# DRAM layouts in which a transfer's successive packets are neighbours, in a two-layer convolution kernel

## The chip, the cores and the metric

The kernel runs on one core of a Trainium2 chip. The metric is device time in microseconds, the median of the runs of one kernel; lower is better. All figures of the kernel before come from its timed runs and from one profiled execution.

The engines are named as the profile names them: PE is TensorE's matmul (PEld its weight loads), DVE is VectorE, ACT is ScalarE, POOL is GpSimd, SP is SyncE, whose sequencer (SPq) here issues every transfer. A packet is one row of one transfer, as the profile counts them; 16 DMA engines move them, and one queue, q1, carries all transfers of the program.

## What is computed

Sixteen images of 64 channels, 128 by 128, go through two residual layers. Both begin with a group norm over 32 groups.

```python
x = x + _L0_conv_ref(_gn(x), L0_conv_gates)          # 4x4 convolution, weights synthesized from gates
x = x + _L1_conv_ref(_gn(x), w_in, fft_w, w1, w3, w5, w_out)

def _L1_conv_ref(x, w_in, fft_w, w1, w3, w5, w_out):
    x = _conv(x, w_in, 0, 1)                          # 64 -> 192 channels, 1x1
    # per 16x16 patch: rfft2, times fft_w, irfft2     -> x
    x1 = _conv(x, w1, 0, c)                           # depthwise 1x1, 3x3, 5x5
    x3 = _conv(x, w3, 1, c)
    x5 = _conv(x, w5, 2, c)
    g = jax.nn.gelu(x1, approximate=False)
    out = _conv(jnp.concatenate([g * x3, g * x5, x1], axis=1), w_out, 0, 1)
    return out
```

## The kernel before

Three stages run one after the other, with a barrier between them. `stage0` synthesizes the weights of the first layer and writes zeros into the borders of a DRAM buffer. `stage1` is layer 0, image by image. `stage2` is layer 1; it takes more than seven tenths of the time.

**What lies in DRAM.** `xs` holds the result of stage 1 (float32, channel by channel, an image's row 512 bytes). `Y1` holds the filtered hidden plane in 16 tiles of 32 rows of 33 (float16), each value as a high and a low part, so 32 planes for each of 192 channels, a plane's row Y1W elements apart. `Gd` holds the two gated planes per channel, again high and low, GW elements each. `Y1` and `Gd` have room for four images (RING). The profile drops digits of names, so Y1 reads Y.

**Stage 1.** For each image SP loads the image twice (`load_img`, two transfers; `load_raw`, four), in rows of 512 bytes, and `post` (L370) stores the result to `xs` in two transfers of 4,096 rows of 512 bytes. The next image's `load_img` into that buffer waits until the store has landed.

**Stage 2.** A body handles one image in 16 halves H of nine units v each. In it four pieces of work are interleaved: the depthwise convolution of image n (`align` L1149 and `conv` L1164 on PE, `gelu`, `product`, then the split into high and low parts on ACT and POOL); the front of image n+1 (norm, 1x1 convolution and patch filter, `expand` L1123, `inverse` L1133); and the projection of image n-1 (`project`, L1179 and L1183), 48 steps t of ten matmuls each, placed by the table STEP_AT, three or four to a half from H = 1. The first image's body has no projection, bodies 1 to 14 are a loop and alike, the last body has no front, and after it the projection of the last image stands alone.

**SP's order.** SP issues every transfer in program order; a wait in front of one holds up all behind it. In a loop body it issues 24 loads of `ct` (`tiles`, L738: 128 rows of 4,496 bytes), 48 stores of `gs` (`gates_store`, L744: 128 of 4,360 bytes), six Y stores (`y_store`, L729: two transfers each, together 4,096 rows of 528 bytes), 48 pairs of operand loads (`operands`: `gt` L757, 128 rows of 4,360 bytes, and `yt` L759, 128 rows of 2,112 bytes), four loads `xin` of the next image (`x_load`, L722: two transfers of 64 rows of 8,192 bytes), and four loads `res` (`residual_in`, L766) and four stores `out` (`residual_out`, L773), each in two transfers of 1,024 rows of 512 bytes. The operands have three buffers, one for each k = t mod 3, so the pair of step t+3 is issued when step t has been computed. The first three pairs of an image are issued at H = 0 (third of its three sub-steps), after a Y store in the second.

**Which rows follow each other.** In `gt` the eight rows of a group are 512 * GW elements (1.1 MB) apart, in `yt` two rows 431,616 bytes apart alternate with a step of one plane, in `ct` four rows are neighbours and then comes a jump of 863,232 bytes, in `xin` the rows of successive partitions are 65,536 bytes apart.

## Time and profile before

| | us |
|---|---|
| median of 3 timed runs | 10016.69 (10013.4, 10016.69, 11151.87) |
| profiled execution, its own time | 9997.92 |
| its span, first to last instruction | 9995.8 |
| PE busy | 8258.1 (83%) |
| DVE busy | 5332.2 (53%) |
| ACT busy | 3765.6 (38%) |
| POOL busy | 3657.0 (37%) |
| transfers of q1 | 1507712 packets, 1904.62 MB, 82.9% of 16 engines' span |

Busy shares are means over three stages with different limits, so a stage is read for itself. The share of the DMA engines is the sum of the packets' own times over 16 engines; packets can overlap, so that it can pass 100%. The granted clock is a share of TensorE's full 2.4 GHz; its other level here is 0.5. A line that says who waited gives the time that an engine stood still before an instruction, and what came last for it.

### The profile page before, as it was taken

What the parts mean: (1) busy time and instruction counts of PE and PEld (TensorE: products, weight loads), DVE (VectorE), ACT (ScalarE), POOL (GpSimd) and SP (SyncE); (2) the same over time, 40 slices, a digit from 0 to 9 for tenths busy, and PEclk for the clock granted to TensorE, in tenths of its full rate; (3) what the DMA queues carried; (4) which work ended last, traced back from release to release, by engine and by line L of the source; (5) the groups of instructions that cost most, each with busy time, mean ns of one, the idle gap of its engine ahead of it and who ended that gap; (6) DMA issues with size and microseconds to landing.
All of it is one profiled execution on the core that took longest, in us unless ns stands there. A gap on an engine that the chain in (4) does not pass through costs nothing.

```text
span 9995.8 us, 191789 instructions
## 1 busy us (share of the span) xinstructions
PE 8258.1 (83%) x68304; PEld 4608.4 (46%) x68304; DVE 5332.2 (53%) x7025; ACT 3765.6 (38%) x5412; POOL 3657.0 (37%) x2637
## 2 busy tenths in 40 slices
PE   1999999995587879788888879788888889788895
PEld 0444444442454545455454545454554545454441
DVE  2222222221476667566666667575666667575651
ACT  0110111110254445444444445444444545444440
POOL 2211222220244444444444444444444444444430
PEclk5999999997699999999999999899999999999995
DMA  9455555552257999999999999999999999999999
GB/s 84 68 101 101 96 87 88 88 94 51 51 145 183 239 230 250 230 240 236 237 236 233 240 231 247 232 239 229 238 242 230 239 234 246 233 239 232 235 287 226
DMA packets 1508589, 1916.01 MB, mean 192 GB/s; under 512 B 105408, under 2 KB 1155136, under 8 KB 1499392
## 3 DMA queue, kind: packets, MB, share of 16 engines
q1 hardware_dynamic: 1507712, 1904.62, 82.9%
q8 instruction: 514, 8.42, 0.4%
q14 instruction: 363, 2.97, 0.1%
HBM read 1130.35 MB, written 774.05 MB: 191 GB/s over the span
## 4 chain that ended last, share of the span: by engine, by line
issue 40%; POOL 24%; PE 5%; DMA 2%; DVE 2%; ACT 1%; SPq 1%; POOLq 0%; DVEq 0%; ACTq 0%
POOL gs L853 14%; POOL y L848 7%; POOL xn L842 3%; DMA yt<-Y 2%; PE dw L1164 2%; PE front L1123 1%; DVE cw L987 1%; SPq L757 1%; PE front L1133 1%; PE pd L1183 0%; DVE f L1016 0%; PE pd L1179 0%; DVE g L1038 0%; PE mid L1149 0%; DMA xin<-xs 0%
## 5 line engine op out<-in xcount | busy, mean ns | idle before, releaser
L1164 PE MATMUL dw<-ct,cw 128*128 128x363 f16 x18432 | 3292.1, 327 | 0.0
L853 POOL TENSOR_TENSOR gs<-g,gs 128x1090 f16<-128x1090 f32 x768 | 1822.9, 2374 | 2858.2 <-ACT gs L929 2858.2
L1164 PEld LDWEIGHTS dw<-ct,cw 128*128 128x128 f16 x18432 | 1704.9, 100 | 1384.2 <-issue 519.4
L554 PE MATMUL psC<-xn,c_Wc 128*128 (+1 forms) x9216 | 2042.0, 384 | 132.5 <-DVE img L493 88.9
L1038 DVE TENSOR_TENSOR g<-dw,g 128x363 f32<-128x363 f32 x2304 | 1200.6, 529 | 871.4 <-PE dw L1164 779.2
L923 ACT ACTIVATE g<-mid,c_w1g 128x363 f32<-128x363 f32 x2304 | 1175.2, 557 | 1171.5 <-PE mid L1149 1116.0
L848 POOL TENSOR_TENSOR y<-unfolded,y 128x512 f16<-128x512 f32 x768 | 1035.0, 1371 | 1252.6 <-ACT y L917 1252.6
L554 PEld LDWEIGHTS psC<-xn,c_Wc 128*128 128x128 f16 x9216 | 902.4, 98 | 1260.6 <-issue 132.5
L929 ACT ACTIVATE gs<-g 128x1090 f16<-128x1090 f32 x768 | 852.7, 1110 | 1352.0 <-DVE g L1038 1351.8
L987 DVE TENSOR_TENSOR cw<-c_tabs,c_cmask 128x1024 f16<-128x1024 f16 x768 | 1294.6, 1686 | 0.0
L1179 PE MATMUL pd<-yt,c_W 128*64 128x512 f16 x3072 | 530.8, 428 | 608.0 <-DMA yt<-Y 599.6
L493 DVE TENSOR_TENSOR img<-psC,img 128x512 f32<-128x512 f32 x256 | 176.7, 690 | 1578.8 <-PE psC L554 1302.7
L401 POOL TENSOR_TENSOR xn<-raw,xn 128x2064 f16<-128x2064 f32 x64 | 254.7, 3980 | 1649.3 <-ACT xn L434 1645.5
L1123 PE MATMUL front<-c_Win,xn 128*128 128x128 f16 x9216 | 605.6, 224 | 274.3 <-DVE unfolded L1030 248.2
L1023 DVE TENSOR_TENSOR fx<-f,fx 128x1024 f16<-128x1024 f32 x384 | 652.7, 1700 | 214.5 <-ACT fx L906 212.2
L1133 PE MATMUL front<-c_Bi,fx 128*128 128x128 f16 x9216 | 624.1, 228 | 159.9 <-DVE fx L1023 159.8
L421 ACT ACTIVATE sd<-tmp 128x1 f32<-128x1 f32 x32 | 6.5, 203 | 1960.2 <-DVE tmp L471 1960.2
L1123 PEld LDWEIGHTS front<-c_Win,xn 128*128 128x128 f16 x9216 | 543.8, 100 | 409.1 <-DVE unfolded L1030 361.1
L1183 PE MATMUL pd<-gt,c_Wg 128*64 128x512 f16 x4608 | 699.6, 414 | 0.0
L1133 PEld LDWEIGHTS front<-c_Bi,fx 128*128 128x128 f16 x9216 | 577.3, 103 | 227.4 <-DVE fx L1023 199.8
L1149 PE MATMUL mid<-ct,c_sel 32*32 32x363 f16 x9216 | 587.2, 331 | 77.2 <-ACT g L923 76.7
L1016 DVE TENSOR_TENSOR f<-front,c_wf 128x512 f32<-128x512 f32 x768 | 492.5, 682 | 261.2 <-PE front L1123 261.1
(98 smaller groups left out, 5576.5 us busy)
## 6 DMA issues: line engine op xcount, KB each, us to landing
Gd<-gs SPq DMA_DIRECT2D x768, 545.0 KB, 6.5
gt<-Gd SPq DMA_DIRECT2D x768, 545.0 KB, 9.2
ct<-Y SPq DMA_DIRECT2D x384, 562.0 KB, 9.3
Y<-y SPq DMA_DIRECT2D x192, 1056.0 KB, 16.8
yt<-Y SPq DMA_DIRECT2D x768, 264.0 KB, 9.1
img<-in_x SPq DMA_DIRECT2D x32, 2048.0 KB, 24.5
raw<-in_x SPq DMA_DIRECT2D x64, 1024.0 KB, 18.1
xs<-img SPq DMA_DIRECT2D x32, 2048.0 KB, 18.9
```

The source lines that it names most:

```text
L554: last = nc.tensor.matmul(psC[:, p, :], a["Wc"][:, wi, si * 4 + kw, :], view(xn[b][:], di * (RP + 2) * FR_W + (c * 4 + si) * FR_W + kw, [[ ...
L848: last = nc.gpsimd.tensor_tensor(placed(s, 1, e), unfolded(e), placed(s, 0, e), ALU.subtract)
L853: nc.gpsimd.tensor_tensor(gs[S % 3][:, 1], g[S % 2][:], gs[S % 3][:, 0], ALU.subtract).then_inc(glo, 1)
L923: nc.scalar.activation(g[S % 2][:, b * NB:b * NB + NB], mid[:, (S * SUB + b) % 2, 0:NB], ACT.Gelu, scale=a["w1g"][:, S:S + 1]).then_inc(gl, 1)
L929: nc.scalar.activation(gs[S % 3][:, 0], g[S % 2][:], ACT.Copy).then_inc(ghi, 1)
L987: nc.vector.tensor_tensor(view(cw[S % 3][:], 0, [[128, 8], [4, 32], [1, 4]]), view(a["tabs"][:], S * 256, [[32, 8], [1, 32], [0, 4]]), vie ...
L1023: nc.vector.tensor_tensor(fx[:, 1], f32[:], fx[:, 0], ALU.subtract).then_inc(ready, 1)
L1038: nc.vector.tensor_tensor(g[S % 2][:, at], dw[:, b, 0:NB], g[S % 2][:, at], ALU.mult).then_inc(gate, 1)
L1123: last = nc.tensor.matmul(front[:, r, pw * 128:(pw + 1) * 128], view(xn[:], patch(di, s) + (pw * 2 + r) * 128, [[1, 128]]), a["Win"][:, wi ...
L1133: last = nc.tensor.matmul(view(front[:, mh, :], pw * 4, [[16, 32], [1, 4]]), fx[:, di, mh, pw * 128:(pw + 1) * 128], a["Bi"][:, wi, mh, :] ...
L1164: last = nc.tensor.matmul(dw[:, b, 0:NB], cw[S % 3][:, wi, q, :], view(ct[G % 3][:], s * Y1W + b * NB + (q // 2) * TP + q % 2, [[1, NB]]), ...
L1183: last = nc.tensor.matmul(pd[C * h:C * h + C, :], a["Wg"][:, wi, k, :], view(gt[k][:], di * GW + 16 * h * TP + at, [[TP, 16], [1, 32]]), s ...
```

## The change

The shapes of the computation and its order on PE, DVE, ACT and POOL stay as they are; two elementwise operations on `gs` get 14 elements more per row (1,104 for 1,090). What moves is where things lie in DRAM, and with it the shape of the transfers:

- `Y1` becomes tile, group of eight channels, then 16 rows (four channel pairs, high and low, two channels). A row is 2,304 bytes. `ct` reads 16 rows that are neighbours, as eight packets of 4,608 bytes, `yt` 128 neighbouring rows. The Y store becomes eight transfers of 512 rows of 528 bytes, each from every other partition (`every_other`), whose successive rows are one tile apart, 884,736 bytes.
- `Gd` becomes block of 64 channels, tile, 128 rows of 4,416 bytes. `gt` reads 128 rows without a gap. A `gs` store writes eight every-other rows in each of 16 tiles.
- `xs` is ordered by half image, channel, row modulo 4, and each channel's half gets 256 bytes of padding. `post` is eight transfers of 1,024 rows of 512 bytes (as many rows as before). `res` reads one row of 8,192 bytes per partition in one transfer; `xin` reads four pieces of 2,048 bytes per partition in one transfer.
- `out` is written as one block of 1 MB per store, 8,192 bytes per partition, in one transfer; the host puts the order right afterwards.
- The order of partitions in `ct`, `yt` and `gt` changes, so masks, tables and weights are permuted on the host to match.
- In stage 0 the second strip of zeros per row of Y1 is 62 elements wide instead of 34; the number of rows is the same.

The diff, without the parts that only permute masks and tables and the same edits of semaphore counts elsewhere:

```diff
-Y1W = 1124
+Y1W = 1152
 GN_ = 33 * TP
-GW = 1090
+GW = 1104
...
-Y1N = HID * 32 * Y1W
+Y1G = 16 * Y1W
+Y1P = NG * Y1G
+Y1N = 16 * Y1P
+GDR = 2 * GW
+XP = 64 * HW + 64
+XIM = P * XP
...
+def every_other(ap, off, dims, p0):
+
+    step = ap.ap[0][0]
+    return bass.AP(tensor=ap.tensor, offset=ap.offset + p0 * step + off, ap=[[2 * step, C // 2]] + [list(d) for d in dims])
...
-                for off in (0, Y1W - 34):
-                    sp.dma_start(dram(a["Y1"], par * Y1N + off, [[Y1W * rows, 64], [Y1W, rows], [1, 34]]),
-                                 view(zero[:], 0, [[34, rows], [1, 34]], 64)).then_inc(zst, 16)
+                for off, wide in ((0, 34), (1090, Y1W - 1090)):
+                    sp.dma_start(dram(a["Y1"], par * Y1N + off, [[Y1W * rows, 64], [Y1W, rows], [1, wide]]),
+                                 view(zero[:], 0, [[34, rows], [1, wide]], 64)).then_inc(zst, 16)
...
-                    sp.dma_start(dram(xs, n * IM + par * HW, [[HW * HW, C], [2 * HW, RP], [1, HW]]),
-                                 view(img[b][:], 0, [[HW, RP], [1, HW]], C, C * par)).then_inc(img_out[b], 16)
+                    for h in range(2):
+                        for odd in range(2):
+                            sp.dma_start(dram(xs, n * XIM + h * C * XP + (2 * odd + par) * 16 * HW, [[XP, C], [HW, 16], [1, HW]]),
+                                         view(img[b][:], (32 * h + odd) * HW, [[2 * HW, 16], [1, HW]], C, C * par)).then_inc(img_out[b], 16)
...
-                for h in range(2):
-                    sp.dma_start(view(xin[:], 0, [[HW, 16], [1, HW]], C, C * h),
-                                 image_rows(a["xs"], n, h, 16 * qq, 16, 1)).then_inc(x_in, 16)
+                sp.dma_start(view(xin[:], 0, [[4 * HW, 4], [1, 4 * HW]]),
+                             dram(a["xs"], n * XIM + qq * 4 * HW, [[XP, P], [16 * HW, 4], [1, 4 * HW]])).then_inc(x_in, 16)
...
             def y_store(n, k, half):
                 sp.wait_ge(ylo, filt_no(n, k + 1, 4 * half + 4))
                 sp.sem_inc(issued, 1)
                 for h in range(2):
-                    sp.dma_start(dram(a["Y1"], (n % RING) * Y1N + k * C * Y1W + 1 + (16 * h + 8 * half + 1) * TP,
-                                      [[Y1W, C], [HID * Y1W, 32], [1, HALF // 2]]),
-                                 view(y[:], half * (HALF // 2), [[HALF, 32], [1, HALF // 2]], C, C * h)).then_inc(y_out[half], 16)
+                    for s in range(2):
+                        for part in range(2):
+                            sp.dma_start(dram(a["Y1"], (n % RING) * Y1N + k * 8 * Y1G + (2 * part + s) * Y1W + 1 + (16 * h + 8 * half + 1) * TP,
+                                              [[4 * Y1W, 32], [Y1P, 16], [1, HALF // 2]]),
+                                         every_other(y[:], part * HALF + half * (HALF // 2), [[2 * HALF, 16], [1, HALF // 2]],
+                                                     C * h + s)).then_inc(y_out[half], 16)
...
-                    sp.wait_ge(y_out[half], (n * KC + G // 8 + 1) * 32)
+                    sp.wait_ge(y_out[half], (n * KC + G // 8 + 1) * 128)
                 sp.sem_inc(issued, 1)
-                sp.dma_start(ct[G % 3][:], dram(a["Y1"], (n % RING) * Y1N + G * 8 * Y1W,
-                                                [[HID * Y1W, 32], [2 * Y1W, 4], [1, 2 * Y1W]])).then_inc(c_in[G % 3], 16)
+                sp.dma_start(ct[G % 3][:], dram(a["Y1"], (n % RING) * Y1N + G * Y1G,
+                                                [[Y1P, 16], [2 * Y1W, 8], [1, 2 * Y1W]])).then_inc(c_in[G % 3], 16)
...
-                sp.dma_start(dram(a["Gd"], (n % RING) * GDN + (S // 2) * P * 4 * GW + (S % 2) * 2 * GW, [[4 * GW, P], [1, 2 * GW]]),
+                G = S // 2
+                sp.dma_start(dram(a["Gd"], (n % RING) * GDN + G // 8 * 16 * P * GDR + (G % 8 * 16 + S % 2) * GDR,
+                                  [[P * GDR, 16], [2 * GDR, 8], [1, GDR]]),
                              gs[S % 3][:]).then_inc(g_out[S % 3], 16)
...
-                sp.dma_start(gt[k][:], dram(a["Gd"], (n % RING) * GDN + k * P * 32 * GW + at * 32 * GW,
-                                            [[2 * GW, 16], [512 * GW, 8], [1, 2 * GW]])).then_inc(d_in[k], 16)
-                sp.dma_start(yt[k][:], dram(a["Y1"], (n % RING) * Y1N + at * 2 * HID * Y1W + k * C * Y1W + 1 + TP,
-                                            [[Y1W, C], [HID * Y1W, 2], [1, 32 * TP]])).then_inc(d_in[k], 16)
+                sp.dma_start(gt[k][:], dram(a["Gd"], (n % RING) * GDN + (k * 16 + at) * P * GDR,
+                                            [[8 * GDR, 16], [GDR, 8], [1, GDR]])).then_inc(d_in[k], 16)
+                sp.dma_start(yt[k][:], dram(a["Y1"], (n % RING) * Y1N + at * Y1P + k * 8 * Y1G + 1 + TP,
+                                            [[8 * Y1W, 16], [Y1W, 8], [1, 32 * TP]])).then_inc(d_in[k], 16)
 
             def residual_in(n, i):
-                sp.wait_ge(r_out, (n * 4 + i - 1) * 32 + OPEN * 64)
+                sp.wait_ge(r_out, (n * 4 + i - 1) * 16 + OPEN * 32)
                 sp.sem_inc(issued, 1)
-                for h in range(2):
-                    sp.dma_start(view(res[i % 2][:], 0, [[HW, 16], [1, HW]], C, C * h),
-                                 image_rows(a["xs"], n, h, i, 16, 4)).then_inc(r_in, 16)
+                sp.dma_start(res[i % 2][:].rearrange("p a b -> p (a b)"),
+                             dram(a["xs"], n * XIM + i * 16 * HW, [[XP, P], [1, 16 * HW]])).then_inc(r_in, 16)
 
             def residual_out(n, i):
                 sp.wait_ge(added, n * 16 + 4 * i + 4 + OPEN)
                 sp.sem_inc(issued, 1)
-                for h in range(2):
-                    sp.dma_start(image_rows(a["out"], n, h, i, 16, 4),
-                                 view(res[i % 2][:], 0, [[HW, 16], [1, HW]], C, C * h)).then_inc(r_out, 16)
+                sp.dma_start(dram(a["out"], n * IM + i * P * 16 * HW, [[16 * HW, P], [1, 16 * HW]]),
+                             res[i % 2][:].rearrange("p a b -> p (a b)")).then_inc(r_out, 16)
...
-    d["w3"] = np.repeat(wx, 2, 0)
-    d["wg"] = wg.transpose(0, 3, 2, 1, 4).reshape(P, KC, C)
+    d["w3"] = wx[p // 4 * 2 + p % 2]
+    d["wg"] = wg.transpose(2, 0, 3, 1, 4).reshape(P, KC, C)
...
-    out = r.results[0]["out_dram"].reshape(N, C, HW, HW)
+    out = r.results[0]["out_dram"].reshape(N, 4, 2, C, 16, HW).transpose(0, 3, 2, 4, 1, 5).reshape(N, C, HW, HW)
```

How this stands in SP's program, at two places. The first is the beginning of the last body (the loop bodies have the same order): ct is a tile load, Gd<-gs a store of gated planes, Y<-y the Y store, res<-xs the residual, gt and yt the operands of the first projection steps. Before:

```order
L738 DMA ct<-Y 128x1x2248
L744 DMA Gd<-gs 128x2180 x2
L729 DMA Y<-y 64x32x264 x2
L738 DMA ct<-Y 128x1x2248
L744 DMA Gd<-gs 128x2180
L766 DMA res<-xs 64x16x128 x2
L757 DMA gt<-Gd 128x1x2180
L759 DMA yt<-Y 128x1x1056
```

With the change:

```order
L750 DMA ct<-Y 128x1x2304
L757 DMA Gd<-gs 16x8x2208 x2
L740 DMA Y<-y 32x16x264 x8
L750 DMA ct<-Y 128x1x2304
L757 DMA Gd<-gs 16x8x2208
L779 DMA res<-xs 128x2048
L771 DMA gt<-Gd 128x2208
L773 DMA yt<-Y 128x1056
```

No transfer has changed its place: the Y store is eight instead of two, the residual one instead of two, and the shapes are others.

The second place is in the first body, where SP loads the next image's `xin` between stores. Before:

```order
L729 DMA Y<-y 64x32x264 x2
L738 DMA ct<-Y 128x1x2248
L744 DMA Gd<-gs 128x2180
L722 DMA xin<-xs 64x2048 x2
L744 DMA Gd<-gs 128x2180
```

With the change:

```order
L740 DMA Y<-y 32x16x264 x8
L750 DMA ct<-Y 128x1x2304
L757 DMA Gd<-gs 16x8x2208
L731 DMA xin<-xs 128x4x512
L757 DMA Gd<-gs 16x8x2208
```

Here too the order stands; `xin` is one transfer, of 512 pieces in place of 128.

## Rows read from the trace of the kernel before

**Rows 1.** Page, the span in 40 slices: DMA engines' busy tenths

```profile
DMA  9455555552257999999999999999999999999999
```

**Rows 2.** Windows: stretch, length, busy (xcount) of PE, PEld, DVE, ACT, POOL; PEclk, DMA share, GB/s

```profile
2781.60:3140.00 358.40, 291.40 (x2864) 185.75 (x2864) 262.08 (x310) 197.74 (x297) 181.69 (x102) 0.94 0.55 145
5382.50:5833.00 450.50, 380.27 (x3680) 226.62 (x3680) 292.93 (x362) 218.40 (x328) 201.62 (x112) 0.94 0.97 237
9392.00:9770.00 378.00, 328.70 (x2790) 171.70 (x2788) 214.43 (x266) 157.40 (x242) 145.72 (x73) 0.95 1.00 266
9770.00:9996.00 226.00, 113.02 (x490) 35.95 (x490) 18.47 (x18) 1.11 (x1) 2.25 (x1) 0.53 0.99 222
```

**Rows 3.** Who waited for whom, 5382.5 to 5833: total us, times, longest

```profile
PE pd L1179 <- DMA yt<-Y: 33.3, 6, 18.3
ACT xin L884 <- DMA xin<-xs: 17.1, 3, 12.0
```

**Rows 4.** Timeline of PE in that body: start, us, instruction, [idle before <- releaser]

```profile
5404.30 1.06 PE L1179 MATMUL pd<-yt,c_W 128*64 128x512 f16 x4 [18.26 <-DMA yt<-Y]
...
5541.58 0.64 PE L1179 MATMUL pd<-yt,c_W 128*64 128x512 f16 x4 [2.90 <-DMA yt<-Y]
5549.24 0.79 PE L1149 MATMUL mid<-ct,c_sel 32*32 32x363 f16 x8 [3.40 <-ACT g L923]
...
5688.34 1.06 PE L1179 MATMUL pd<-yt,c_W 128*64 128x512 f16 x4 [8.88 <-DMA yt<-Y]
```

**Rows 5.** Timeline of SP's queue in that body: issue start and duration

```profile
5389.95 4.23 SPq L757 DMA_DIRECT2D gt<-Gd  x1
5394.39 0.56 SPq L759 DMA_DIRECT2D yt<-Y  x1
...
5536.43 13.78 SPq L773 DMA_DIRECT2D out_dram<-res  x2
...
5671.07 5.07 SPq L757 DMA_DIRECT2D gt<-Gd  x1
```

**Rows 6.** DMA at 16:110, 1050:1072, 1100:1121, 5376.5:5383, 5438:5440, 9800:9822, in this order

```profile
DMA packets 47636, 3.30 MB, mean 35 GB/s; under 512 B 47613, under 2 KB 47633, under 8 KB 47634
...
DMA packets 7673, 3.92 MB, mean 178 GB/s; under 512 B 16, under 2 KB 7673, under 8 KB 7673
...
DMA packets 7200, 3.66 MB, mean 174 GB/s; under 512 B 48, under 2 KB 7200, under 8 KB 7200
...
DMA packets 2288, 1.22 MB, mean 187 GB/s; under 512 B 17, under 2 KB 2284, under 8 KB 2287
...
DMA packets 207, 0.78 MB, mean 392 GB/s; under 512 B 29, under 2 KB 29, under 8 KB 206
...
DMA packets 1885, 5.45 MB, mean 248 GB/s; under 512 B 206, under 2 KB 206, under 8 KB 1885
```

**Rows 7.** DMA at 2409:2415, the first xin load alone: packets, share of 16 engines

```profile
DMA packets 160, 1.05 MB, mean 175 GB/s; under 512 B 32, under 2 KB 32, under 8 KB 32
...
q1 hardware_dynamic: 160, 1.05, 77.2%
```

**Rows 8.** DMA issues of the whole run: count, size, median us to landing

```profile
Wo<-ws SPq DMA_DIRECT2D x4, 64.0 KB, 2.2
```

**Rows 9.** Who waited for whom, 300 to 2400 (stage 1)

```profile
PE psC L554 <- DVE img L493: 88.9, 14, 6.7
```

**Rows 10.** Who waited for whom, 9392 to 9770 and 9770 to 9996

```profile
PE pd L1179 <- DMA yt<-Y: 42.7, 10, 17.8
...
PE pd L1179 <- DMA yt<-Y: 95.6, 39, 23.0
```

**Rows 11.** Timeline of PE near 9800: two successive steps of the last projection

```profile
9797.39 1.07 PE L1179 MATMUL pd<-yt,c_W 128*64 128x512 f16 x4 [0.87 <-DMA yt<-Y]
...
9798.25 1.49 PE L1183 MATMUL pd<-gt,c_Wg 128*64 128x512 f16 x6
...
9800.68 1.07 PE L1179 MATMUL pd<-yt,c_W 128*64 128x512 f16 x4 [0.95 <-DMA yt<-Y]
```

More of the change, by code:

```diff
@@ L359, in prep @@
             def prep(n, b, m):
-                sp.wait_ge(img_out[b], OPEN + m * 32)
+                sp.wait_ge(img_out[b], OPEN + m * 128)
                 if not isinstance(n, int) or n:
@@ L382, in _ @@
             post(N - 1, 1)
-            sp.wait_ge(img_out[0], OPEN + 32 * (N // 2))
-            sp.wait_ge(img_out[1], OPEN + 32 * (N // 2))
+            sp.wait_ge(img_out[0], OPEN + 128 * (N // 2))
+            sp.wait_ge(img_out[1], OPEN + 128 * (N // 2))
         @block.gpsimd
@@ L654, in until @@
                 eng.wait_ge(s, value)
-        def image_rows(ap, n, h, row, rows, step):
-            return dram(ap, n * IM + (64 * h + row) * HW, [[HW * HW, C], [step * HW, rows], [1, HW]])
         def patch(part, s):
@@ L715, in _ @@
             sp.wait_ge(zpad, 3)
-            sp.sem_inc(r_out, OPEN * 64)
+            sp.sem_inc(r_out, OPEN * 32)
             def x_load(n, qq):
@@ L830, in _ @@
             residual_out(N - 1, 3)
-            sp.wait_ge(r_out, 32 * 4 * N + OPEN * 64)
+            sp.wait_ge(r_out, 16 * 4 * N + OPEN * 32)
         @block.gpsimd
@@ L1339, in _layouts @@
     d["fw"] = np.stack([fw[:, pos], fw[:, neg]]).reshape(2, HID, 2, P).transpose(3, 2, 0, 1)
-    d["d_Bf"] = _split(phi.reshape(2, P, 256)[:, :, :P].transpose(2, 0, 1)).transpose(1, 0, 2, 3)
+    rows = 4 * (np.arange(8) % 4) + np.arange(8) // 4
+    d["d_Bf"] = _split(phi.reshape(2, P, 16, 16)[:, :, rows].reshape(2, P, P).transpose(2, 0, 1)).transpose(1, 0, 2, 3)
     tiles = phi.reshape(256, 4, 4, 4, 4)[:, :, oi, :, :]
```

18 lines of the change are left out of this document (9 added, 9 removed).

## The prediction

> **What bounds the kernel now.** I read the 40 slices first: the DMA engines are half busy in stage 1 (up to slice 11) and at nine tenths or more from slice 15 to the end [rows 1]. So the question is stage 2. A loop body there lasts 450.5 us with DMA at 0.97 and PE busy for 380.27 us at a granted clock of 0.94; the first body, which loads no operands, has DMA at 0.55 and the same clock [rows 2]. PE is therefore the engine that is nearly full, and DMA is the one that holds it up at a few places. Those are in the list of waits: per body 33.3 us in six waits for the operands of the projection, and ACT stands 17.1 us for `xin` [rows 3]. The timeline of PE shows where: 18.26 us at the body's first projection step, 8.88 us three hundred microseconds later, the rest small, and 3.40 us behind ACT [rows 4]. SP's timeline shows what stands ahead of them. The first `gt` is issued behind the residual's 2,048 short rows and takes 4.23 us to issue, against 0.56 us for a `yt` that nothing obstructs; the `gt` before the 8.88 us stands 5.07 us behind a Y store; the `out` pair holds SP for 13.78 us [rows 5]. What else PE waits for in the body comes from DVE's and ACT's chain; it has no transfer in it and stays.
>
> **What a packet costs.** In stretches where the queue is full, length times 16 over packets gives the time of one on its engine [rows 6]: 31.6 ns for the 68-byte rows of the zeros (94 us, 47,636), 45.9 and 46.7 ns for 512 bytes written and read in stage 1 (22 us, 7,673; 21 us, 7,200), 45.5 ns for the 528 bytes of a Y store (6.5 us, 2,288). The first two make a line, 31.6 ns plus 0.032 ns per byte beyond 68; at 4.4 KB it says 171 ns, and the stretch with `gs` stores and `ct` loads alone gives 180 ns (2 us, 178 without the semaphores' packets). So rows that follow each other closely lie on the line. `gt` and `yt` do not: 210 ns each (22 us, 1,679) at a mean of 3.2 KB, where the line says 134 ns. Nor does `xin` when it runs alone: 0.772 of 6 us on 16 engines for 128 packets is 579 ns [rows 7], where the line says 293 ns. What these reads above the line share, and the packets on it do not, is that each next row lies far from the last. The change makes `gt` and `yt` blocks of neighbouring rows, so I take the line for them.
>
> **The change part by part, for one loop body.**
> Operands: 48 pairs are 768 packets per engine; 76 ns less for each is 58 us of queue. If the distance is not what slows them, nothing; I take the line, since `ct`, whose rows are mostly neighbours, is on it in the same full queue.
> Residual and `out`: 16 transfers of 64 packets per engine at 46 ns are 47 us; 8 transfers of 8 packets of 8 KB are 19 us by the line or 37 us at `xin`'s 579 ns. Freed: 10 to 28 us.
> `xin`: 8 transfers of 4 packets at 579 ns are 18.5 us; 4 of 32 packets at 95 ns are 12 us. Freed: 6 us.
> Y store: 4,096 packets of the same size, 256 per engine, 11.6 us each, in eight transfers for two. I take no difference (the slower rival is about this). SP needs about 0.6 us per issue, 5 us for eight, which the 11.6 us of packets cover.
> Pitches of whole 64 bytes: packets of unaligned pitch already run at 180 ns, so nothing; 14 elements more in 1,104 lengthen two operations by some 1%, on ACT and POOL, which are busy for 218.42 and 201.62 of 450.50 us [rows 2]; were they on the path, 1% of these would be 2 us.
> Together the queue loses 74 to 92 of its 437 us (0.97 of 450.5), so DMA falls to about 0.8 of an unchanged body.
>
> That is no gain by itself, since PE waits only at the places above. Ahead of the first step, from the Y store on, each engine has 11.6 us of Y, 1.4 of `ct`, 1.4 of `gs`, 5.9 of residual and 3.4 of the pair: 23.7 us. With the change it is 11.6, 1.4, 1.4, 2.3 to 4.6 and 2.1: 18.8 to 21.1 us. That saves 3 to 5 us by packets, and what was queued before the Y store is shorter as well; I take 6 of the 18.3 us (3 to 10). The 8.88 us have two pairs and a Y store ahead; I take 4 (2 to 8.9). The other 6.1 us of operand waits go with the `out` pair: 5.5 (3 to 6.1). ACT's wait for `xin` costs PE the 3.40 us seen and perhaps as much again: 5 (0 to 10). The clock: 0.94 means up to 27 us lost to the lower of its two levels, 1.2 GHz; in the last projection, where PE stands half of the time, it is at 0.53 [rows 2], so the lower level goes with the stops, and with the larger ones shortened I take 8 (0 to 13). Sum: 28.5 us per body (8 to 48), so the body goes to 422 us; 14 bodies give 399 us (112 to 672).
>
> Last body: PE waits 42.7 us for operands in 378 us [rows 2, 10]; half of that and 4 us of clock, 25 us (10 to 43).
> Last projection: 226 us with DMA at 0.99 [rows 2], of which PE waits 95.6 us for operands [rows 10]. A step is 3.29 us from start to start [rows 11]; its pair is 16 packets of 210 ns, 3.4 us, so DMA sets it. With 2.1 us per pair PE's own 1.07 and 1.49 us at the lower clock and the way from one step to the next set it, about 2.9 us: 48 steps save 19 us, and the long waits around the residual's 14 transfers most of the rest. I take 60 us (30 to 90).
> The four `xin` loads ahead of the first body: the same 6 us, there with nothing to hide them. Zeros in stage 0: 24,576 packets 56 bytes longer, 3 us lost.
> Stage 1: the store has 8,192 packets of 512 bytes before and after. Written and read rows of either step run at 46 ns there, so distance is not what limits them, and I take nothing. PE stands 88.9 us in stage 1 [rows 9] behind the load that waits for this store; that is the most to gain or about the most to lose.
>
> Sum: 399 + 25 + 60 + 6 - 3 = 487 us. The profiled execution spans 9995.8 us, which leaves 9509, with 2 us around it 9511. The median of the runs is 19 us above that execution's own time, so 9530 us. The bounds of the terms alone give 155 to 808 us, 9210 to 9860.
>
> **The rivals.**
> *All operand waits go.* If an emptier queue lets the pairs be there even behind a Y store, the body loses 33.3 + 10 + 13 us, 56: 14 bodies, 43, 90 and 3 us are 920 us, 9095 us. For it: the first body shows the front's waits alone, at 0.55 DMA. Against it: the Y store keeps its 11.6 us and comes right before the first pairs.
> *The rows' place does not matter.* Then `gt` and `yt` stay at 210 ns and only residual and `out` gain: 14 times some 12 us, 10 and 20 us at the end, 200 us, 9815 us; close to it, if Y bursts alone set the waits. For it: these loads also differ from the packets on the line in direction, or in which rows the 16 engines read at once. Against it: `ct`, which is a read too.
> *Slower: the Y store in eight transfers.* If each of the six transfers more occupies the queue for what a lone small one takes to land, 2.2 us [rows 8], a Y store grows by 13 us. Two of the six stand right before a stall: 26 us. For the other four, three steps of 9.4 us each (450.5 / 48) are 28 us of cover; 25 us of store and the pair's own way, 9.9 us from issue to use [rows 4, 5], exceed it by 7: some 30 us. Less the gain of 28 us the body is 28 us longer, 14 times 390, less 90 at the end: 10,310 us. It decides from about 6.5 us more per store. Against it: in stage 1 four transfers of 1 MB run at 46.7 ns a packet and two of 2 MB at nearly the same rate [rows 6]; but these have 2,048 rows each, not 512. The Trainium skill, DMA: Bandwidth & Descriptors, section Rules for kernel authors, speaks for this rival: many small transfers should become one large one. Its fixed cost of about 2.0 us per DMA (section Anatomy of one DMA, SWDGE path) would make it, as an estimate, 12 us per store; a lone transfer here agrees with that (2.2 us), queued ones do not.
>
> **How the numbers follow.** Forecast 0.55; all waits gone 0.15; place without effect 0.2; slower 0.1, of which some part would only cancel the gain. A measurement of this kernel tells about 2% from no change, so faster means below 9816 us. The forecast and the first rival lie there wholly, half of the second too: 0.80. The other half and a part of the last lie within 2%: 0.14. Slower: 0.06. The range is 9220 to 9850 us: the forecast's own, and of the others the near part of the first and most of the second.
>
> **What would show it.** In the loop body: DMA share near 0.8; `gt`, `yt` and `xin` sooner to land; the first operand wait about 12 us, the second about 5; ACT's wait for `xin` a few us; SP's `out` issue short. A Y store's landing time unchanged, and stage 1 as long as before. The last projection near 165 us. The prediction is wrong if Y stores land later than now, if the pairs do not run faster, or if the body's waits turn out to be DVE's chain once DMA is out of the way.

## The result

The changed kernel takes 9723.02 us (median of 4 runs) where the kernel before takes 10024.29 us (4 runs beside it): a ratio of 0.9705, 95% interval 0.9686 to 0.9724. That is 3% faster and inside the range, but it is 0.6 of the gain that was forecast. One of the 4 runs before, of 11151.87 us, was in a slow state and is left out of the ratio. The chips of the experiments differ by up to 3% in the time of the same kernel, so each ratio is to runs of the kernel before on the same chip, and lengths of stages from different chips differ by that too.

The two profiled spans differ by 260 us (9995.8 and 9736.0). SP's timeline cuts them at the issue of the first load of `res` of an image: in before at 3135.23 us and, for the last image alone, at 9782.43 us; in the changed kernel, SP's queue reads:

```profile
3107.25 0.38 SPq L779 DMA_DIRECT2D res<-xs  x1
...
5306.51 0.69 SPq L779 DMA_DIRECT2D res<-xs  x1
...
5747.15 0.99 SPq L779 DMA_DIRECT2D res<-xs  x1
...
9265.34 0.43 SPq L779 DMA_DIRECT2D res<-xs  x1
...
9584.50 0.33 SPq L779 DMA_DIRECT2D res<-xs  x1
```

| stretch | before, us | after, us | change | forecast |
|---|---|---|---|---|
| up to the first `res` | 3135.2 | 3107.3 | -28 | -3 |
| 14 loop bodies: one, and the change of all 14 | 450.6 | 439.9 | -150 | -399 |
| last body | 338.9 | 319.2 | -20 | -25 |
| last projection | 213.4 | 151.5 | -62 | -60 |

So the end is as forecast, the start gained something that was not expected at all, and the loop gave little more than a third of what was forecast. (These cuts lie some 52 and 12 us later than the two of [rows 2] at 9392 and 9770, so the lengths of the last two stretches differ from those.)

The profile after begins with the slices, which answer to [rows 1]; from slice 15 on DMA stands at 8 or 9 tenths where it stood at 9 throughout:

```profile
DMA  9366545662156988988888888988888898988998
```

The windows of a loop body, the last body and the last projection (columns as in [rows 2]):

```profile
5306.50:5747.20 440.70, 380.95 (x3682) 226.65 (x3680) 295.58 (x362) 219.33 (x329) 201.81 (x114) 0.94 0.89 244
9265.30:9584.50 319.20, 283.54 (x2355) 144.47 (x2353) 180.03 (x222) 133.03 (x203) 123.33 (x59) 0.95 0.95 289
9584.50:9736.00 151.50, 85.64 (x480) 32.65 (x480) 16.86 (x16) 0.00 (x0) 0.00 (x0) 0.71 0.89 321
```

In the body DMA's share is 0.89, not 0.8; PE is busy for 380.95 us against 380.27, at the same granted clock of 0.94. In the last projection the clock rose from 0.53 to 0.71 and DMA is no longer full.

Who waited for whom in that body, which answers to [rows 3]:

```profile
PE pd L1191 <- DMA yt<-Y: 22.6, 3, 10.9
...
PE front L1135 <- DVE unfolded L1042: 14.6, 11, 4.8
...
PE front L1115 <- DVE xn L1021: 9.1, 2, 4.7
...
ACT xin L896 <- DMA xin<-xs: 5.2, 2, 3.9
PE front L1115 <- DVE unfolded L1042: 4.9, 1, 4.9
PE front L1145 <- DVE fx L1035: 4.1, 2, 2.8
...
PE mid L1161 <- ACT g L935: 1.1, 1, 1.1
```

PE's operand waits fell by 10.7 us (33.3 to 22.6), three in place of six. ACT's wait for `xin` fell from 17.1 to 5.2 us. What else PE waits for stood so in the body of [rows 3], before:

```profile
PE front L1123 <- DVE unfolded L1030: 12.8, 11, 3.5
...
PE front L1103 <- DVE xn L1009: 7.5, 2, 4.3
PE front L1133 <- DVE fx L1023: 6.8, 2, 4.7
PE mid L1149 <- ACT g L923: 4.3, 2, 3.4
...
PE front L1103 <- DVE unfolded L1030: 3.2, 1, 3.2
```

So the front's waits for DVE were 30.3 us in these four groups and are 32.7 now. The three operand stalls that are left, on PE's timeline, answer to [rows 4]:

```profile
5317.72 1.06 PE L1191 MATMUL pd<-yt,c_W 128*64 128x512 f16 x4 [10.85 <-DMA yt<-Y]
...
5591.35 1.06 PE L1191 MATMUL pd<-yt,c_W 128*64 128x512 f16 x4 [7.95 <-DMA yt<-Y]
...
5701.61 0.64 PE L1191 MATMUL pd<-yt,c_W 128*64 128x512 f16 x4 [3.75 <-DMA yt<-Y]
```

SP's queue around the first two shows what stands ahead of them, as in [rows 5]: a Y store, now eight transfers, takes 11.26 and 10.49 us to issue, and the operands come behind it, after a `ct`, a `gs` and a `res` in the first place and at once in the second. The `gt` takes 1.30 us to issue for 4.23, and an `out` store 0.36 for 13.78:

```profile
5292.10 11.26 SPq L740 DMA_DIRECT2D Y<-y  x8
...
5307.54 1.30 SPq L771 DMA_DIRECT2D gt<-Gd  x1
...
5570.20 10.49 SPq L740 DMA_DIRECT2D Y<-y  x8
5580.94 1.31 SPq L771 DMA_DIRECT2D gt<-Gd  x1
```

The packets, read as in [rows 7] by their own times (share of 16 engines times length times 16, over packets). First a stretch of the last projection with pairs alone, 9595 to 9605 us; then two stretches in the loop with one kind alone, `gs` stores at 5338 to 5340 and `ct` loads at 5326 to 5328:

```profile
DMA packets 1060, 3.17 MB, mean 317 GB/s; under 512 B 111, under 2 KB 111, under 8 KB 1060
q1 hardware_dynamic: 1060, 3.17, 97.7%
...
DMA packets 60, 0.26 MB, mean 132 GB/s; under 512 B 0, under 2 KB 0, under 8 KB 60
q1 hardware_dynamic: 60, 0.26, 65.1%
...
DMA packets 76, 0.35 MB, mean 175 GB/s; under 512 B 0, under 2 KB 0, under 8 KB 76
q1 hardware_dynamic: 76, 0.35, 70.5%
```

The pairs run at 147 ns a packet, 164 ns without the semaphores' 111 (about 9 ns each), where [rows 6] gave 210 by the stretch's length: the operands did become fast. But a `gs` packet now takes 347 ns and a `ct` packet 297, where the two kinds together ran at 180 ns before, in the stretch with 178 packets of [rows 6]. So the rows that the projection reads became faster, and those that the convolution writes and reads became slower. The experiments ask why.

### The profile page after: what moved, and what is told of

Its sections match the earlier page's. It is cut to its first block, busy times and chain, and to the rows that moved or that the text cites. A ratio compares the mean times of both kernels' runs of the same rounds, so it can differ in the third digit from the quotient of the medians.

```text
span 9736.0 us, 193235 instructions
## 1 busy us (share of the span) xinstructions
PE 8227.6 (85%) x68304; PEld 4601.3 (47%) x68304; DVE 5355.9 (55%) x7025; ACT 3775.6 (39%) x5412; POOL 3653.5 (38%) x2637
## 4 chain that ended last, share of the span: by engine, by line
issue 39%; POOL 25%; PE 5%; DVE 2%; DMA 2%; ACT 1%; SPq 1%; POOLq 0%; DVEq 0%; ACTq 0%
POOL gs L865 15%; POOL y L860 7%; POOL xn L854 3%; PE dw L1176 2%; DMA yt<-Y 1%; PE front L1135 1%; DVE cw L999 1%; PE pd L1195 1%; PE front L1145 0%; PE pd L1191 0%; PE mid L1161 0%; DVE f L1028 0%; SPq L740 0%; DVE g L1050 0%; PE front L1125 0%
## 5 line engine op out<-in xcount | busy, mean ns | idle before, releaser
L865 POOL TENSOR_TENSOR gs<-g,gs 128x1104 f16<-128x1104 f32 x768 | 1834.7, 2389 | 2765.8 <-ACT gs L941 2765.8
L941 ACT ACTIVATE gs<-g 128x1104 f16<-128x1104 f32 x768 | 860.9, 1121 | 1401.3 <-DVE g L1050 1401.1
L1145 PE MATMUL front<-c_Bi,fx 128*128 128x128 f16 x9216 | 601.7, 224 | 132.3 <-DVE fx L1035 131.7
L1195 PE MATMUL pd<-gt,c_Wg 128*64 128x512 f16 x4608 | 679.0, 404 | 0.0
L1145 PEld LDWEIGHTS front<-c_Bi,fx 128*128 128x128 f16 x9216 | 556.4, 100 | 200.2 <-DVE fx L1035 172.3
```

Source lines behind the costliest of these rows:

```text
L865: nc.gpsimd.tensor_tensor(gs[S % 3][:, 1], g[S % 2][:], gs[S % 3][:, 0], ALU.subtract).then_inc(glo, 1)
L941: nc.scalar.activation(gs[S % 3][:, 0], g[S % 2][:], ACT.Copy).then_inc(ghi, 1)
L1145: last = nc.tensor.matmul(view(front[:, mh, :], pw * 4, [[16, 32], [1, 4]]), fx[:, di, mh, pw * 128:(pw + 1) * 128], a["Bi"][:, wi, mh, :] ...
L1195: last = nc.tensor.matmul(pd[C * h:C * h + C, :], a["Wg"][:, wi, k, :], view(gt[k][:], di * GW + 16 * h * TP + at, [[TP, 16], [1, 32]]), s ...
```

## The experiments

**Which part gave what.** The change has two parts that can be made apart: `xs`, `out` and their loads and stores; and the planes `Y1` and `Gd`.

```diff
-                for h in range(2):
-                    sp.dma_start(view(xin[:], 0, [[HW, 16], [1, HW]], C, C * h),
-                                 image_rows(a["xs"], n, h, 16 * qq, 16, 1)).then_inc(x_in, 16)
+                sp.dma_start(view(xin[:], 0, [[4 * HW, 4], [1, 4 * HW]]),
+                             dram(a["xs"], n * XIM + qq * 4 * HW, [[XP, P], [16 * HW, 4], [1, 4 * HW]])).then_inc(x_in, 16)
...
-                for h in range(2):
-                    sp.dma_start(view(res[i % 2][:], 0, [[HW, 16], [1, HW]], C, C * h),
-                                 image_rows(a["xs"], n, h, i, 16, 4)).then_inc(r_in, 16)
+                sp.dma_start(res[i % 2][:].rearrange("p a b -> p (a b)"),
+                             dram(a["xs"], n * XIM + i * 16 * HW, [[XP, P], [1, 16 * HW]])).then_inc(r_in, 16)
...
```

That is `xs_alone`, with `post` and `out` to match, on the kernel before. `planes_alone` is the changed kernel with the same edits undone.

> The kernel before with only the new order of xs and out (res, out and xin in one transfer each, post in eight), Y1 and Gd as before. The forecast gave res and out 10 to 28 us of queue per body and xin 6, and the out and xin waits to them: loop body 450 to about 437, the last projection 226 to about 200, the whole 9790 us. If the waits move instead of vanishing: body 447 to 449, the whole 9900 us or more.

> The changed kernel with xs, res, out and xin as before, only Y1 and Gd in the new order. Theory A (neighbours): gt and yt give 58 us of queue per body and lose nothing: body about 440, last projection about 185, the whole 9800 us. Theory B (dealing): what gt and yt gain in the queue gs and ct lose again, body 447 to 450, the gain is in the last projection alone, where there is no gs and no ct, the whole 9900 to 9940 us.

`xs_alone` 0.9797 (0.9781 to 0.9813), `planes_alone` 0.9871 (0.9854 to 0.9887). Their product is 0.967, so the parts add up to about the whole (0.9705). The window of a loop body in `xs_alone`:

```profile
5296.50:5729.40 432.90, 377.81 (x3672) 225.92 (x3673) 292.88 (x358) 217.58 (x327) 199.43 (x111) 0.94 0.89 246
```

and in `planes_alone`:

```profile
5317.80:5762.80 445.00, 383.12 (x3681) 227.39 (x3680) 296.88 (x362) 219.44 (x329) 202.89 (x114) 0.93 0.91 242
```

The part that the forecast priced at 16 to 34 us of queue per body (`res`, `out` and `xin`) brought more than the planes, which were to bring 58.

Both ran on one chip, with `pitch_alone` (below: the kernel before but for a pitch). There a mean body takes 446.7 us, with `xs_alone` 434.6 and with `planes_alone` 441.9; the last projection takes 208.5, 195.4 and 168.7 us. So `xs` and `out` gave about what was expected, 12 us a body, while the planes gave 5 us a body, where one theory had some 10 and the other 0 to 3, and otherwise their gain is in the last projection, where there is no `gs` and no `ct`. What went wrong lies in the planes.

**What makes a packet slow: neighbours, or the way in which rows are dealt out?** `gt` before read 16 groups of 8 rows, the 8 far apart. The new `gs` store and the new `ct` load are 16 groups of 8 too; the old `gs` was one even step over 128 rows and the old `ct` 32 groups of 4. So two things moved together in the change: the distance of the rows, and the shape of the steps, that is, how many neighbouring partitions follow each other before the next step. Two runs take them apart. `gt_groups` keeps the neighbours and restores the groups; `gt_far_even`, on the kernel before, keeps the rows far apart and takes away the groups of 8.

```diff
-                                            [[8 * GDR, 16], [GDR, 8], [1, GDR]])).then_inc(d_in[k], 16)
+                                            [[8 * GDR - 64, 16], [GDR, 8], [1, GDR]])).then_inc(d_in[k], 16)
```

That is `gt` in `gt_groups`. The two steps of the old line are one even step over 128 rows; 64 elements less at each eighth row break it, and nothing else. Both runs multiply other values, and only their transfers are compared. In `gt_far_even` it is

```diff
-                                            [[2 * GW, 16], [512 * GW, 8], [1, 2 * GW]])).then_inc(d_in[k], 16)
+                                            [[1054, 32], [1024 * GW, 4], [1, 2 * GW]])).then_inc(d_in[k], 16)
```

Here 32 groups start 2,108 bytes apart, less than a row, so that rows of successive groups overlap by half; the rows that follow each other inside a group are 2.2 MB apart.

> The changed kernel, but the operand load gt takes its 128 rows as 16 groups of eight neighbours whose groups start 64 elements early, so that the rows no longer stand at one even step; it reads slightly shifted values, so that the result is another. Theory A (the forecast: a packet is on the line when the next row is its neighbour in DRAM): gt rows stay at about 172 ns, the loop body at 440 us, the whole at 9720 us. Theory B (what counts is how the rows are dealt out: an even step over 128 partitions runs on the line, an outermost step of 16 groups of eight partitions at half the rate, wherever the rows lie): gt rows go back to about 300 to 340 ns, the last projection from 151 to 200 us or more, the loop body to 445 to 450 us, the whole to 9800 to 9900 us.

> The kernel before, with the rows of gt still far apart (four rows 2.2 MB apart follow each other, then a step of 2,108 bytes), but dealt as 32 groups of 4 for 16 groups of 8. The rows are not those that the projection needs, so it multiplies other values; bytes, packets and order stay. Theory of the dealing: the packets of gt go from about 300 ns to about 175, the last projection loses 20 to 35 us, the loop body 4 to 10, ratio 0.98 to 0.99. Theory of the neighbours: the rows are as far apart as before, gt stays near 300 ns, ratio 1.00.

`gt_groups` 0.9905 (0.9885 to 0.9925): beside the changed kernel's 0.9705, from another chip, 2% of the time is lost by that alone; the last projection takes 190.2 us for 151.5, a little less than was expected. `gt_far_even` 0.981 (0.9792 to 0.9827): 2% won by that alone, on the old layout; the last projection there takes 175.0 us for 213.4 (208.5 on another chip), a little more than was expected. Ten microseconds of pairs in the last projection of `gt_groups`, at 9714 to 9724:

```profile
DMA packets 880, 2.58 MB, mean 258 GB/s; under 512 B 96, under 2 KB 96, under 8 KB 880
q1 hardware_dynamic: 880, 2.58, 104.1%
```

and of `gt_far_even`, at 9566 to 9576:

```profile
DMA packets 1176, 3.39 MB, mean 339 GB/s; under 512 B 131, under 2 KB 131, under 8 KB 1176
q1 hardware_dynamic: 1176, 3.39, 93.6%
```

Without the semaphores' packets these are 211 and 142 ns a packet (as above, 9 to 14 ns for each of those). The stretch of the last projection in [rows 6], read in the same way, gives 215 for 210:

```profile
q1 hardware_dynamic: 1885, 5.45, 103.5%
```

| pairs of the last projection | rows of `gt` | dealt as | ns a packet |
|---|---|---|---|
| before [rows 6] | 1.1 MB apart | 16 groups of 8 | 215 |
| `gt_groups` | neighbours | 16 groups of 8 | 211 |
| `gt_far_even` | 2.2 MB apart | 32 groups of 4 | 142 |
| after | neighbours | 128 in one step | 164 |

The mean of a pair mixes two lengths. By the packets' own times in the traces, a `gt` packet of the last projection has a median of 307, 301, 169 and 171 ns in these four rows. The distance does nothing that these show; the groups of 8 decide. A second thing shows in these runs: `yt` was not touched in either, yet its median over the whole run is 86 ns in `gt_far_even` for 141 before, and 136 in `gt_groups` for 86 in the changed kernel. `yt` was never slow by itself; it was held up by the `gt` beside it.

The Trainium skill, DMA: Bandwidth & Descriptors, section The descriptor swizzle, says that in a transfer over 128 partitions each engine serves two runs of four neighbouring partitions, and SBUF — State Buffer, section Door 1: The DMA port swizzle, that four neighbouring partitions share a port to SBUF. If groups of 8 put eight neighbouring partitions on one engine, it would by these reach two ports, and two engines would meet at each; the traces agree in that 4 are fast (169 ns) and 8 are slow (301 ns), but no run here shows the ports or which engine moved a packet, so this stays a possible reason.

**The same for a store.** `gs_even` gives the `gs` store of the changed kernel one even step.

```diff
-                sp.dma_start(dram(a["Gd"], (n % RING) * GDN + G // 8 * 16 * P * GDR + (G % 8 * 16 + S % 2) * GDR,
-                                  [[P * GDR, 16], [2 * GDR, 8], [1, GDR]]),
+                sp.dma_start(dram(a["Gd"], (n % RING) * GDN + G * 2 * P * GDR + S % 2 * GDR, [[2 * GDR, P], [1, GDR]]),
```

> The changed kernel with the gs store alone dealt evenly: 128 rows, each two rows' pitches after the last, one even step over all partitions. The rows come to lie where other rows belong, so the gated planes that the projection reads are misplaced; bytes, packets and order are those of the changed kernel. If the dealing over the engines sets the time of a packet: the lone gs windows go from about 347 ns a packet to about 175, ct stays near 296, and the body falls by 5 to 10 us from the 440. If a store that scatters over DRAM rows is slow by its writing, the gs packets stay above 300 ns.

> The changed kernel as it is, beside the next three on one chip, so that their loop bodies can be compared. Both theories: a ratio near 0.97, a body near 440 us, the first operand stall near 11 us and the second near 8 us.

On this chip the changed kernel has 0.9694 (0.9664 to 0.9724) and a mean body of 450.7 us, and `gs_even` 0.9578 (0.9545 to 0.9611) and 442.0. Two microseconds of `gs` alone, at 4610 to 4612:

```profile
DMA packets 101, 0.45 MB, mean 223 GB/s; under 512 B 0, under 2 KB 0, under 8 KB 101
q1 hardware_dynamic: 101, 0.45, 54.8%
```

That is 174 ns for 347. The edit also moves the rows of a store together, so it does not by itself separate distance from shape; `both_even_2`, below, does, where a `gs` store keeps jumps of 282,624 bytes but has 32 groups of 4. Alone, at 4126 to 4128, it shows

```profile
DMA packets 97, 0.36 MB, mean 179 GB/s; under 512 B 16, under 2 KB 16, under 8 KB 97
q1 hardware_dynamic: 97, 0.36, 44.2%
```

which is 173 ns without the semaphores' 16. Writing in groups of 8 is as slow as reading in them; the body of `after_again`, forecast near 440, is longer on this chip, as is the kernel before.

**Both sides even.** A layout in which no transfer has groups of 8: `Y1` and `Gd` are ordered by block of 64 channels, then tile, then 128 rows, so that `gt` and `yt` still read 128 rows in one step, while `gs` and `ct` become 32 groups of 4. The order of the hidden channels is permuted on the host; the diff leaves that out, and the addresses of the Y store and of `yt`.

```diff
-Y1G = 16 * Y1W
-Y1P = NG * Y1G
-Y1N = 16 * Y1P
+Y1G = 8 * Y1W
+Y1P = P * Y1W
+Y1K = 16 * Y1P
+Y1N = KC * Y1K
...
-                                                [[Y1P, 16], [2 * Y1W, 8], [1, 2 * Y1W]])).then_inc(c_in[G % 3], 16)
+                                                [[64 * Y1W, 32], [2 * Y1W, 4], [1, 2 * Y1W]])).then_inc(c_in[G % 3], 16)
...
-                                  [[P * GDR, 16], [2 * GDR, 8], [1, GDR]]),
+                                  [[64 * GDR, 32], [2 * GDR, 4], [1, GDR]]),
```

> The changed kernel with another order of the rows in Y1 and Gd: a block per 64 channels and tile as before, but inside it first the upper half of the partition index, so that the gs store and the ct load step evenly through 32 groups of four partitions, while gt and yt still read 128 neighbouring rows; the hidden channels are renumbered on the host. Theory A (neighbours): the gs store's rows still jump and ct's still come in fours with a jump, so nothing changes or ct gets slower than with eight neighbours: 9720 to 9780 us. Theory B (dealing): gs rows fall from about 340 ns alone to about 172, ct rows from 296 to about 180, DMA share of a loop body from 0.89 to about 0.78, the body from 440 to 430 to 437 us, the whole to 9580 to 9690 us.

> The version with gs and ct dealt evenly, with the Y store in its old place, once more, beside the next one on the same chip. Ratio near 0.96, body 424 us on a chip like that of its first run and some 10 us longer on one like that of the runs with the late Y store.

0.9595 (0.9579 to 0.9611) and 0.9608 (0.9592 to 0.9624). A body's window in the second:

```profile
5235.50:5662.40 426.90, 377.52 (x3683) 224.92 (x3680) 295.39 (x361) 219.82 (x329) 203.34 (x114) 0.95 0.78 253
```

PE's wait for operands in that window:

```profile
PE pd L1192 <- DMA yt<-Y: 17.2, 2, 10.7
```

and `ct` alone, at 4964 to 4966:

```profile
DMA packets 88, 0.33 MB, mean 166 GB/s; under 512 B 16, under 2 KB 16, under 8 KB 88
q1 hardware_dynamic: 88, 0.33, 40.5%
```

`ct` takes 0.405 of 2 us times 16 over 72 packets, some 178 ns without the semaphores, for 297. DMA's share is 0.78, the 0.8 that the prediction wanted, and a body takes 426 us in the mean. But a stall of 10.7 us is still there, with DMA a fifth idle.

**What makes the stall that is left.** Ahead of the first pairs stands the Y store. `y_late` issues each Y store behind the pairs of its sub-step; `both_y_late` does the same in the version with both sides even.

```diff
-                        if h == 0 and sub == 1:
-                            if w == 0 and tr == 0:
-                                y_store(n, 1, 1)
...
                         if proj and H == 0 and sub == 2:
                             for t in range(KC):
                                 operands(n - 1, t)
...
+                        if h == 0 and sub == (2 if H == 0 else 1):
+                            if w == 0 and tr == 0:
+                                y_store(n, 1, 1)
...
```

> The changed kernel with each Y store issued behind the operand pairs of its sub-step (at H = 0 behind the first three pairs) instead of ahead of them. Theory that the Y store's burst of 11.6 us of packets, right ahead of the pairs, makes the two operand stalls that are left (10.9 and 7.95 us): both shrink to some 2 to 3 us and the body loses 12 to 16 us, near 425 us; ratio to the kernel before about 0.95. Rival, that the queue's mean load (share 0.89, with the slow gs and ct packets) makes them: the stalls stay within 2 us of what they are and the ratio is near 0.97. A further one, that what waits for the Y store is next: the ct loads behind it come later, PE waits for them and the body is no shorter.

> The version in which gs and ct too are dealt evenly over the 16 engines, with the Y store behind the operands as in the run y_late. If burst and slow packets act by themselves: the body of 424 us loses the 10.4 us stall that was left and the clock gives some back, 410 to 415 us, ratio near 0.945. If the even dealing had already taken what the store's place can give: a body of 420 to 424 us and a ratio near 0.96.

> The same with the Y store behind the operands. If the store's burst acts also where gs and ct are fast: the first operand stall of some 10 us falls to below 4, the body is 8 to 14 us shorter than in the run before it and the ratio 0.93 to 0.94. If the even dealing had already taken it: less than 4 us between the two bodies.

`y_late` 0.9424 (0.94 to 0.9447) on the chip where the changed kernel had 0.9694; its bodies are 431.4 us for 450.7. `both_y_late` on the same chip 0.9324 (0.9301 to 0.9347), bodies 424.3. `both_y_late_2`, beside `both_even_2`, 0.9461 (0.9445 to 0.9477), bodies 415.5 for 426.0. A body's window in the changed kernel on that chip (`after_again`):

```profile
5370.80:5821.40 450.60, 376.79 (x3680) 224.20 (x3680) 296.84 (x361) 218.96 (x328) 202.00 (x113) 0.94 0.91 239
```

and in `y_late`:

```profile
5277.90:5707.70 429.80, 380.21 (x3680) 226.53 (x3680) 297.15 (x361) 219.14 (x328) 202.73 (x112) 0.95 0.92 251
```

PE's wait for operands in these two, first of `after_again`:

```profile
PE pd L1191 <- DMA yt<-Y: 34.8, 5, 16.6
```

```profile
PE pd L1191 <- DMA yt<-Y: 9.8, 3, 6.7
```

The theory of the burst (the Y store's 11.6 us of packets, all at once) was right in the place and off in the sizes: the longest stall fell from 16.6 to 6.7 us, not to 2 or 3, and yet the body lost 19 us where 12 to 16 were expected; on this chip the stalls were longer to begin with (34.8 us in the body shown, for 22.6). What had waited for the Y store did not suffer: the `ct` behind it does not appear among PE's waits. DMA's share is 0.91 and 0.92, and the operand waits fall by 25 us all the same: most of what stops PE here is the order in the queue and not its load. The load counts too: with `gs` and `ct` even as well, a body takes 424.3 us for 431.4. For `both_y_late` that body is near what its rival expected (420 to 424), yet its ratio is below both forecasts, 0.945 and 0.96; `both_even` was not run on this chip, so the pair on the other chip decides. The same two views of `both_y_late_2`, window and wait:

```profile
5174.60:5590.00 415.40, 374.92 (x3680) 224.00 (x3680) 295.45 (x361) 219.04 (x328) 201.97 (x112) 0.97 0.82 259
```

```profile
PE pd L1192 <- DMA yt<-Y: 5.1, 1, 5.1
```

The operands cost 5.1 us in one wait for 17.2 in two, a little above what was expected; the body is 10.5 us shorter, as expected, and the ratio 0.946 where 0.93 to 0.94 was. The clock is 0.97 for 0.95, and PE is busy for 2.6 us less than in `both_even_2`. This version beats both kernels: 2.5% less than the changed one by ratio (0.9461 to 0.9705 on chips whose times of before differ by about 1%; on the slower chip 0.9324 to 0.9694, 3.8%).

**The pitch alone.** The first 28 us lie ahead of stage 2. In SP's timeline the first load of an image stands at 167.30 us before and at 144.75 after, so 22.5 of them go in stage 0, where the zeros are written. `pitch_alone` gives the kernel before the new pitch of `Y1`, 2,304 bytes for 2,248, and with it the wider second strip.

```diff
-Y1W = 1124
+Y1W = 1152
-                for off in (0, Y1W - 34):
+                for off, wide in ((0, 34), (1090, Y1W - 1090)):
```

> The kernel before with the rows' pitch of Y alone changed: 1,152 elements (2,304 bytes, a multiple of 64) for 1,124 (2,248 bytes), and with it the second strip of zeros 124 bytes wide for 68. All else, the order of the rows too, is that of before. If the pitch makes the writing of the zeros faster: the first image load starts at about 145 us for 167, and some 20 us go, ratio 0.997 to 0.999. If what moved there came from the new order of the rows: the strip takes as long as before or 3 us longer, ratio 1.000. In the loop body neither expects anything, but the ct packets, 4,608 bytes for 4,496, and their starts on multiples of 64 bytes: 178 ns as now, or less.

0.9974 (0.996 to 0.9987). The first load of an image on SP's queue:

```profile
144.16 8.30 SPq L345 DMA_DIRECT2D img<-in_x  x2
```

and the packets from 16 to 90 us:

```profile
DMA packets 49004, 4.72 MB, mean 64 GB/s; under 512 B 48998, under 2 KB 49002, under 8 KB 49002
```

49,004 packets in 74 us are 24.2 ns each, where [rows 6] had 31.6 ns for shorter ones. So it is the pitch (with the width of the second strip, which was not tried apart from it), not the order of rows. The other 5.5 of the 28 us are no more than executions on different chips differ by: in `gt_far_even`, where nothing was changed up to there, the first `res` was issued at 3128.4 us for 3135.2.

## Why the prediction was right or wrong, point by point

The time fell inside the range, but not by the forecast's own terms: the loop gave 150 of 399 us, and 28 us came from a stage that was to lose 3. (Of its readings, ACT's 218.42 us is 218.40 in [rows 2]; nothing hangs on it.)

*What bounds the kernel, and where it would gain.* The places in stage 2 were right: the first operand stall, ACT's wait for `xin`, `out` on SP, and the last projection are where the time went; stage 1 stayed, with PE's 88.9 us [rows 9] now at

```profile
PE psC L567 <- DVE img L506: 89.5, 14, 6.6
```

*"What these reads above the line share ... is that each next row lies far from the last."* This step failed. It was read from a correlation, in which distance and dealing went together; the sentence of the second rival, "or in which rows the 16 engines read at once", came nearest to the cause and was given a chance only within a rival in which `gt` and `yt` stay slow. `gt` did go to the line, for the other reason, and `yt` came along.

*"I take the line for them", 58 us of queue, and nothing for `gs` and `ct`.* This step failed in the second half. The prediction priced neither: it took `ct` as proof that neighbours are fast, and did not see that the change gives `ct` and `gs` the very shape that `gt` lost. From 180 ns for the two together, a `gs` packet went to 347 ns and a `ct` packet to 297 when alone. So the queue lost 0.97 of 450.5 less 0.89 of 440.7, 45 us, where 74 to 92 were forecast. With both made even it is 0.97 of 450.5 less 0.78 of 426.9, 104 us, and the body comes to 424 to 426 us, near the 422 forecast. That agreement is of the whole only, and luck in part: its terms are others.

*First stall 18.3 us, 6 less.* Right: 10.85, 7.4 less. *Second stall, 4 less.* Missed: 7.95 of 8.88 us remain, and the Y store ahead of it is the likely reason: in `y_late`, with every store behind, the largest wait of the body is 6.7 us and the three together 9.8, though on another chip. *The other 6.1 us go, 5.5.* Mis-sized: 3.75 us remain, 2.4 went. *ACT's wait for `xin`, 5.* In part: PE's wait for ACT fell by 3.2 us (4.3 to 1.1), and PE's waits for DVE in the front took 2.4 back (30.3 to 32.7).

*The clock, 8 us per body.* This step failed: 0.94 before and after, PE busy 380.27 and 380.95 us. The clock came back only where hardly a stall was left: 0.97 and 374.92 us in `both_y_late_2`. The terms that failed leave, of 28.5 us: 8 of the clock, 3 of the second stall, 3 of the other waits, and 4 of ACT's wait and the front, less the 1.4 that the first stall gave beyond its 6. That is 17, and 17.8 are what lies between 28.5 and the 10.7 that a body lost.

*Last projection, 60 us less.* The sum was right, 62, and its split was not, so that is luck: 19 us were put to faster pairs and most of the rest to the residual. With `planes_alone`, where the residual is as before, it takes 168.7 us for 208.5 in `pitch_alone` on the same chip, 40 less; with `xs_alone`, where the pairs are as before, 195.4, 13 less. *Last body, 25 us less.* 20, within its bounds.

*The zeros, 3 us lost, and "pitches of whole 64 bytes ... so nothing".* This step failed: 22.5 us were won in stage 0. The reason given, that packets of unaligned pitch ran at 180 ns, was a row of 4.4 KB packets; for rows of 68 bytes it did not hold.

*The slower rival, the Y store as eight transfers.* Refuted: the eight issue in 10.5 to 11.3 us, what the 11.6 us of packets take, and each lands in 7.1 us by the profile's page. In the loop, from a store's first issue to the end of its last packet, the trace has 15.9 us in the median, for 16.9 before. That many small transfers should become one large one (the Trainium skill, DMA: Bandwidth & Descriptors, section Rules for kernel authors) was not felt here, with pieces of 264 KB in a queue at a share of 0.89. *The rival that the rows' place does not matter* was right in its condition and wrong in its outcome, since place did not matter and `gt` became fast all the same; its 200 us for `res` and `out` are close to what `xs_alone` gave, 192. *All operand waits go* came true nearly for the waits (5.1 us are left in `both_y_late_2`), but only with the store behind them, which the change does not do, and with a body of 415.5 us where that rival's 56 us less would be 394.

## What to carry to other kernels

Look at a transfer's steps over the partitions before its distance in DRAM: for rows of 4.4 to 4.6 KB, one even step over 128, or groups of 4, ran at 169 to 180 ns a row here, and groups of 8 at 297 to 347, for loads and stores; a load that stood beside them was slowed too. When a layout is turned so that the reader becomes even, price the writer anew, since the groups may move to it. And where a queue is in program order, look at what is issued right ahead of the load that PE waits for: moving a store of 11.6 us behind the loads gave 1.5 to 2.8%, half to nearly all of what the whole change of layout had given.

## What was not expected of the hardware

Two of these are above: a `gt` in groups of 8 slows a `yt` beside it from 86 to 141 ns, and the short rows of the zeros go from 31.6 to 24.2 ns with a pitch of 2,304 bytes for 2,248 and a wider second strip; which property of the pitch does it was not tried. A third is the chip itself: on one chip the same kernel took 10217.98 us where others gave 9915 to 10017. In the changed kernel there the median packet of the pairs is what it was, 86 and 171 ns, while the 528-byte rows of the Y store took 65 ns in the mean for 53 in the loop, and its transfers landed in 8.3 us by the profile's page where the first chip gave 7.1. That the version with the store out of the way gains most there fits this; why the chips differ is not shown.

`xin` stays open: in two transfers over 64 partitions it took 579 ns for 8 KB, and `res` as one over 128 takes 309 ns by the trace's median. Its rows are also nearer, 33,024 bytes apart for 65,536, and no run separated the number of partitions from that step.
